# Unread matmuls ahead of four waits of TensorE, and an earlier load of tile numbers, in the second edge stage of a two-layer graph network

### What is the reference?

```python
# layer 0
h = relu(concat(x[src], x[dst], edge_attr) @ W1 + b1)
agg = segment_sum(h @ W2 + b2, dst)
x = layernorm(x + x + (relu(concat(x, agg) @ W3 + b3) @ W4 + b4))
# layer 1
h_all = einsum('nf,rof->rno', x, W)            # per relation, 8 heads of 32
s = leaky(h_all[type, src] . attn_src + h_all[type, dst] . attn_dst)
w = exp(s - max(segment_max(s, dst), 0)[dst])
w = w / segment_sum(w, dst)[dst]
x = layernorm(x + segment_sum(h_all[type, src] * w, dst))
```

### Which lines change?

```diff
+            FILL = {0: 6, 10: 1, 12: 4, 14: 2}
...
                     def body(n, b, u, prev, now, nxt):
+                        group = n
+
+                        def keep_busy(bank, times):
+                            for _ in range(times):
+                                mm(pw[:, bank, :], ident_b[:, :], m.sdt[:, 0:8, 0, :])
+
...
                         def target_scores(n, b, k):
                             if k % 4 == 0:
-                                if k == 0:
+                                if k == 0 and isinstance(group, int) and group < 1:
                                     load_tiles(pe, regs, n)
...
                         def messages(j):
                             t = (n - 1) * GU + j
+                            if j % 2 == 0:
+                                wait_count(pe, s["accumulated"], (n - 1) * (GU // 2) + j // 2 - 1)
+                                keep_busy(j // 2 % 2, FILL.get(j, 0))
+                            if nxt and j == 12:
+                                load_tiles(pe, regs, n + 1)
                             if j % CH == 0:
                                 pe.wait_ge(s["messages"], (n - 1) * (GU // CH) + j // CH + 1)
                             if j == 0:
                                 pe.wait_ge(s["one_hots_wide"], n * 4)
-                            if j % 2 == 0:
-                                wait_count(pe, s["accumulated"], (n - 1) * (GU // 2) + j // 2 - 1)
                             last = mm(pw[:, j // 2 % 2, 0:ROW], ohf[:, 1 - b, j, :], G[:, 1 - b, j, :], ...)
```

### Where does the old version spend its time?

The page is one execution under the profiler, slowest core; times in us unless marked ns, Lnnn a source line. Parts: engine busy times, 40 slices in busy tenths (PEclk is TensorE's granted clock), DMA queues, the critical chain, the costliest instruction groups (busy, mean ns, idle before and its releaser), DMA issues. The chain is left out here.

```text
span 1647.2 us, 33100 instructions
## 1 busy us (share of the span) xinstructions
PE 1421.7 (86%) x8320; PEld 1005.6 (61%) x8321; DVE 1109.4 (67%) x2030; ACT 870.5 (53%) x2145; POOL 799.2 (49%) x809
## 2 busy tenths in 40 slices
PE   6979999999999999869999999858888888888872
PEld 2456777677667767625556788645555555555651
DVE  5369999999999999943444322336666676666667
ACT  2367777777777777601222222275555465555522
POOL 2046666666666666500000100077767767776633
PEclk9989999999999999989999999958777877777776
DMA  4256777767666767762000334333333333333451
GB/s 161 95 143 199 187 200 188 198 186 200 187 196 188 202 184 198 159 230 88 0 1 0 106 136 155 132 106 98 96 89 91 91 85 93 96 89 89 89 50 62
DMA packets 156731, 211.78 MB, mean 129 GB/s; under 512 B 65477, under 2 KB 116873, under 8 KB 156169
## 3 DMA queue, kind: packets, MB, share of 16 engines
q0 software_dynamic: 45056, 139.90, 31.8%
q1 hardware_dynamic: 108216, 64.97, 13.7%
q10 hardware_dynamic: 3408, 6.29, 1.0%
HBM read 181.66 MB, written 29.43 MB: 128 GB/s over the span
## 5 line engine op out<-in xcount | busy, mean ns | idle before, releaser
L640 POOL DMA_INDIRECT G<-A_table,ixr x352 | 391.9, 1113 | 202.8 <-DVE hb L682 96.2
L1236 POOL DMA_INDIRECT G<-L_table,ixr x352 | 359.5, 1021 | 150.4 <-issue 84.6
L1501 PE MATMUL pw<-G,ohf 128*128 128x264 f32 x704 | 299.2, 536 | 64.9 <-DVE G L1277 63.3
L778 PE MATMUL pz<-w1e,ep 128*128 128x512 f32 x704 | 235.2, 415 | 8.4 <-DVE G L674 7.8
L674 DVE TENSOR_TENSOR G<-pz,G 128x1024 f32<-128x1024 f32 x176 | 215.0, 1222 | 30.3 <-PE pz L780 16.6
L780 PE MATMUL pz<-B,ohT 128*128 x704 | 220.2, 394 | 0.0
L1501 PEld LDWEIGHTS pw<-G,ohf 128*128 128x128 f32 x704 | 146.6, 251 | 109.7 <-issue 49.4
L792 PE MATMUL pp<-hb,oh 128*128 128x512 f32 x616 | 174.3, 405 | 31.7 <-DVE hb L682 31.7
L682 DVE SCALAR_TENSOR_TENSOR hb<-G,hb 128x1024 fp32r<-128x1024 f32 x154 | 188.0, 1221 | 2.0
L737 ACT ACTIVATE hb<-G 128x1024 fp32r<-128x1024 f32 x154 | 161.1, 1046 | 2.9 <-DVE G L674 2.9
L792 PEld LDWEIGHTS pp<-hb,oh 128*128 128x128 f32 x616 | 110.1, 188 | 81.2 <-DVE hb L682 40.1
(11 more groups left out here) (213 smaller groups left out, 2033.9 us busy)
## 6 DMA issues: line engine op xcount, KB each, us to landing
ef<-in_efT SPq DMA_DIRECT2D x178, 128.0 KB, 3.3
L_table<-row SPq DMA_DIRECT2D x20, 1056.0 KB, 4.6
G<-A_table,ixr POOLq DMA_INDIRECT x352
G<-L_table,ixr POOLq DMA_INDIRECT x352, 2.8
A_table<-Ab ACTq DMA_DIRECT2D x20, 256.0 KB, 2.0
meta_b<-in_meta SPq DMA_DIRECT2D x184, 4.0 KB
xTs<-in_xT SPq DMA_DIRECT2D x1, 2560.0 KB, 10.0
xs<-in_x SPq DMA_DIRECT2D x1, 2560.0 KB, 19.1
```

What stands on the lines that cost most here:

```text
L640: pool.indirect_dma_start(G[:, j % GR, :], None, A_dram, bass.IndirectOffsetOnAxis(ap=ixr[:, j:j + 1], axis=0)).then_inc(g_in[j % GR], 16)
L778: mm(z, ep[:, j // CE % 2, j % CE * P:(j % CE + 1) * P], m.w1e[:, w, :], start=(w == 0), stop=False)
L1236: pool.indirect_dma_start(G[:, b, j, :], None, T_dram, bass.IndirectOffsetOnAxis(ap=ixr[:, b, j:j + 1], axis=0)).then_inc(g_in[b][j], 16)
L1501: last = mm(pw[:, j // 2 % 2, 0:ROW], ohf[:, 1 - b, j, :], G[:, 1 - b, j, :], start=(j % 2 == 0), stop=(j % 2 == 1))
```

### What were the times without the change?

| What | Value |
|---|---|
| Median of 3 runs | 1649.95 us |
| Profiled execution, its own time | 1648.96 us |
| Its span, first to last instruction | 1647.2 us |
| Mean granted clock of PE | 0.904 |
| PE busy | 1421.7 us (86%) |
| DVE busy | 1109.4 us (67%) |
| ACT busy | 870.5 us (53%) |
| POOL busy | 799.2 us (49%) |
| L1501 PE, messages | 704 records, 299.2 us |
| L1236 POOL, gathers of this stage | 352, 359.5 us |
| L1489 PE, target scores | 1056, weights 82.0 us |

### What was predicted before the run?

A loop through PE, DVE and ACT, slowed by PE's low clock, bounds the kernel at 23.90 us a group; less 1.82 and 0.4 gives 21.7, so POOL's 22.04 paces: 27 us off, 1623 us, range 1610 to 1650.

### What happened to the run time?

Faster: a run takes 1.7% less time than it did.

The changed kernel takes 1622.17 us in the median of four runs (1620.72 to 1622.58), against 1649.33 us for four runs of the kernel before (the three shown above and one beside it). The ratio is 0.9833, 95% interval 0.9821 to 0.9845: 27 us faster. The profiled execution is 1621.94 us with a span of 1620.2.

What follows compares the result with a forecast made beforehand.

Steps and rivals of the forecast that it cites:

- The clock: PE's granted clock in the second edge stage, 1105 to 1605 us: to rise from 0.78 to over 0.95.
- The floor of 22.04 us: POOL's pace a group, from two early groups that hardly waited for PE; the limit under any faster loop.
- The sum: Loop from 23.90 to 21.7 us, POOL then pacing at 22.04: 1.86 us a group over 16 groups, 29.8 us.
- the counts of 26.8 and 29.8: Two counts of the gain in us: 26.8 from POOL's waits for PE, 29.8 from group lengths; the lower taken, 27.
- the tail: Kernel's end, where the last scores wait 0.96 us for a gather: no gain taken, some 2 us either way.
- The loop: Group-to-group path through PE, DVE and ACT: from 23.90 us to 21.7 by gains at front and back.
- Front: Start of a group: DVE's three waits for PE, 0.75, 0.69 and 0.38 us, all vanish, 1.82 us.
- Back: Messages 13 to 15 ahead of edge_max: 1.3 us from the clock less 0.67 for fillers, 0.6; 0.4 taken.
- Load: Tile numbers loaded ahead of message 12: hidden behind four fillers, 0.91 us where 0.70 of stall stood, costing 0.21.
- The fillers' price: 0.23 us per unread matmul at full clock; free in idle time, but 0.46 at message 14 all on the path.
- The stall at the load: PE's 0.70 us stall ahead of L1489: to vanish, the moved load hidden behind four fillers at message 12.
- Only half of it holds: Rival: clock stays up at front or back only, or falls back in some groups; 1632 to 1644 us, chance 0.20.

Runs made afterwards that it cites:

- e5: Changed kernel with only 12 of the 16 gathers a group from the third group on (result incomplete on purpose); 1598.97 us, ratio 0.9702 to before.
- e8: Changed kernel, with POOL copying the next group's row numbers between its gathers 7 and 8, not ahead of the group; 1607.66 us.
- e10: Changed kernel with only the six unread matmuls ahead of message 0, and 12 of 16 gathers a group; 1607.79 us.
- e9: Changed kernel without any unread matmuls, load still moved, and 12 of 16 gathers a group; 1632.93 us.
- e11: Changed kernel with only the unread matmuls ahead of messages 10, 12 and 14, and 12 of 16 gathers a group; 1615.35 us.
- e1: Changed kernel without any unread matmuls; tile-number load still moved ahead of message 12, accumulated wait still first; 1636.24 us, ratio 0.9921 to before.
- e2: Changed kernel with all 13 unread matmuls, but tile numbers loaded in the old place behind message 12; 1618.85 us, ratio 0.9819 to before.
- e7: Changed kernel with eight and four unread matmuls ahead of messages 12 and 14 in place of four and two; 1622.80 us.
- e12: Changed kernel with row numbers copied in the middle of a group and without the two unread matmuls ahead of message 14; 1608.85 us.
- e3: Changed kernel with only the six unread matmuls ahead of message 0, load still moved; 1621.68 us, ratio 0.9832 to before.
- e4: Changed kernel with only the one, four and two unread matmuls ahead of messages 10, 12 and 14, load still moved; 1622.25 us.

### Why was the prediction right, and where it wasn't?

The time (1622 against 1623), its mechanism and its bound came out. That it is right to 1 us is in part luck, as the steps show:

- **The clock.** It was to go from 0.78 to over 0.95; it is 0.96. It still falls in seven groups, now in the middle, behind scores that waited for a gather.
- **POOL sets the pace.** The floor of 22.04 us, read from two early groups, is what the groups came down to: 22.26, or 22.13 without the last. e5 and e8 show POOL's pace by two different edits. The new wait of the scores for gathers was named among the signs.
- **The sum.** The copies' span is 28.2 us shorter, between the counts of 26.8 and 29.8. Nothing was taken for the tail, and 0.6 us came of it; the 1.8 us later start of the stage was not foreseen. Without it the change would have brought 28.8 us, and the lower count, 27, would have been too low.
- **The loop.** 21.7 us was the sum, 21.36 the measurement. But its terms were sized otherwise. *Front*: 1.82 was forecast, 1.24 is what the six bring in e10 over e9, and 0.73 when they come last (e5 over e11). In the changed kernel the first and third of DVE's three waits are gone and 0.37 of the second is left (L1301, for the score matmuls, at 1310.13). *Back*: 0.4 forecast net of the fillers, 0.48 measured beside the front, 0.99 without it. *Load*: counted at nothing beyond cover for its own stall; alone it shortens the loop by 0.62 and the kernel by 13 us (e1, e9), though beside the unread matmuls it brings nothing (e2, under POOL's pace). The terms missed in opposite directions, and the bound covered what was left.
- **The fillers' price.** 0.46 us at message 14 was put on the path in full. In e7 0.67 of 1.32 added showed there, about half, and POOL's pace hid that; in e12 the taking away brought nothing either. What they cost with POOL wholly out of the way was not tried.
- **The stall at the load.** That the four matmuls would cover it was right. That the load had to be moved for it was not: e2.
- **The rivals.** "Only half of it holds" had prices of 1632 to 1644 for one place alone. e3 and e4 came to 1622. The rival's sums leave the loop at 22.75 (front) or 23.3 to 23.5 (back), above POOL's 22.2; e10 and e11 measured 21.84 and 22.09, below it. Missing in them is the load's 0.62, the back is sized too small, and the front's price charges 0.67 for the back's fillers, which e3 does not have. POOL's waits for PE fell to 16.5 us, not to some 30: the wait went over to the scores.

The Trainium skill ("TensorE: Matmul & The Clock Gate", Part 1, "What's actually happening") puts the penalty of the clock's ramp under 1% of a typical kernel's span. Here, where the clock fell twice a group, 27 us came back, 1.6%. The Trainium skill ("TensorE: Matmul & The Clock Gate", "HAM oscillation") counts the extra time as half the throttled time, which gives an estimate of 110 us for the 220 us of the earlier trace rows. With POOL out of the way the loop gained 23.70 - 21.36 = 2.34 us a group, 51 us over 22, about half of that. What bounds the loop then was not tested.

### What carries over to other kernels?

When a stage's clock falls at the same places of every group, look at what stands before each fall, and give PE work that nobody reads in the waits there; then ask at once which other engine sets the next pace, as that limits the gain. Here a floor read from two groups that ran unhindered told the time better than the sum of the parts. Where a bound hides the parts, test them with the bound taken away: here one place of two seemed enough until POOL was out of the way.

### What did the runs show that was not expected?

- Moving a stall of 0.74 us from behind message 12 to ahead of it, with no work added, was worth 13 us: the clock then stayed up over the back of one group in four (e1).
- A load of 16 registers that stalled PE by 0.70 us was no longer noted in its old place once 0.9 us of unread matmuls stood ahead of message 12 (e2).
- POOL sat idle for 0.97 us between a copy and the gather that needs it. With the copy made half a group earlier, the next gather starts 0.16 us behind it, and the kernel is 14.5 us faster (e8).
